# Two heads instead of three between row maxima and scores, with a reordered prologue, in a vision-tower kernel

### Which function is being tuned?

```python
def attention(x, heads, norm):              # N_HEADS = 8, c = 16 columns per head
    q, k, v = project(norm(x))              # x: 8 images x 1025 rows (class row first) x 128
    scores = einsum('bshc,bthc->bhst', q, k) / sqrt(c)
    return einsum('bhst,bthc->bshc', softmax(scores), v)

h = x @ W + position_encoding               # (8, 1024, 29) @ (29, 128)
h = concatenate([cls_tok, h], axis=1)
h = h + out_proj(attention(layernorm(h)))   # first attention
# second block on layernorm(h): another attention, then a mixture of 64 experts,
# each token sent to its top 2, hidden size 512
h = h + ffn(layernorm(h))
```

### What does the change do?

`LEAD = 2` replaces the lead of three heads everywhere. So that the maxima of head h+2 and the scores of head h lie on different partition halves, heads are stacked as (0, 2), (1, 3), (4, 6), (5, 7). The row of maxima is written and waited for once a head, one head ahead, instead of once a pair. In the prologue, the tokens and seven other loads come before the remaining 20; VectorE's memsets are split; ScalarE loads its table by a first Exp; the expert slots are cleared during the first two slots only; and the turns `pt`, `co`, `cf` run among the maxima of head 1. `ck` multiplies the same weights by 64 columns, the 16 columns repeated four times, and the reduction reads the first copy.

```diff
+LEAD = 2
+CK_COLS = 64
-WARM = {"start": 40, "e0": 2, "e1": 40, ... "cq0": 2, "cq1": 18, "pt": 1, "co": 1}
+WARM = {"start": 8, "e0": 2, "e1": 40, ... "cq0": 2, "cq1": 2}
-PROLOGUE = list(EMBED + PREPARE) + ["tm0", "tm1"]
+LATE = ("pt", "co", "cf")
+PROLOGUE = [n for n in EMBED + PREPARE if n not in LATE] + ["tm0"] + list(LATE)
+def half_of(h):
+    return h // 2 % 2
+def stack_of(h):
+    return h // 4 * 2 + h % 2
+def heads_of(p):
+    return [h for h in range(H) if stack_of(h) == p]
...
 # sync: loads
+            early = [(ident[:, :], ident_d), (wq[:, 0, :], wq1), (wk[:, 0, :], wk1), (bq[:, :], bq1), (bk[:, :], bk1)]
+            sp.dma_start(pe_t[:, :, :], pe).then_inc(s["early"], 16)
+            sp.wait_ge(s["clear"], 1)
+            sp.dma_start(xT[0:F_IN, :], x[:, 0:S]).then_inc(s["x"], 16)
+            sp.dma_start(tokw[0:F_IN, :], tokW).then_inc(s["early"], 16)
+            sp.dma_start(clst[0:1, :], cls_tok).then_inc(s["cls"], 16)
+            for dst, src in early:
+                sp.dma_start(dst, src).then_inc(s["early"], 16)
             for dst, src in loads:
                 sp.dma_start(dst, src).then_inc(s["const"], 16)
-            sp.wait_ge(s["clear"], 1)
-            sp.dma_start(clst[0:1, :], cls_tok).then_inc(s["cls"], 16)
-            sp.dma_start(xT[:, :], x[:, 0:S]).then_inc(s["x"], 16)
...
+            def maxima_rows(z, h, name):
+                sp.wait_ge(s["xfree"], z.turn(name) + 1)
+                p0 = HALF * half_of(h) + GRP
+                sp.dma_start(qst[p0:p0 + 1, stack_of(h), :].bitcast(F32),
+                             mT[:, h % 2, :].bitcast(F32)).then_inc(s["mrow%d" % (h % 2)], 16)
...
 # sync: one slot, after
+                maxima_rows(z, 1, "tm1")
                 if z.prev:
-                    sp.wait_ge(s["p2"], UNITS * z.n)
+                    scored(z, 0)
                     stack(3)
+                maxima_rows(z, 2, "tm2")
+                maxima_rows(z, 3, "tm3")
...
+                maxima_rows(z, 4, "tm4")
+                maxima_rows(z, 5, "tm5")
                 if z.nxt:
+                    scored(z, 3)
+                    stack(0, z)
+                maxima_rows(z, 6, "tm6")
                 if z.nxt:
+                    scored(z, 4)
+                    stack(1, z)
+                maxima_rows(z, 7, "tm7")
+                if z.nxt:
+                    spread_class(z.n + 1)
+                    maxima_rows(z, 0, "tm8")
+                    scored(z, 7)
                     stack(2)
...
 # sync: prologue
-            for p in range(4):
-                stack(p)
-                if p == 0:
-                    spread_class(0)
-            sp.wait_ge(s["xfree"], z.turn("tm1") + 1)
-            maxima_rows(0)
+            stack(0)
+            stack(1)
+            spread_class(0)
+            stack(2)
+            maxima_rows(z, 0, "tm0")
+            stack(3)
...
 # tensor: class keys
+                    keys = bdp[:, 1, :, :].rearrange("p i h -> p (i h)").unsqueeze(1).broadcast_to(
+                        [P, CK_COLS // (2 * H), 2 * H])
                     for c in range(NC):
-                        o = psX[:, 2 * c * H:2 * (c + 1) * H]
+                        o = psX[:, CK_COLS * c:CK_COLS * (c + 1)]
...
 # tensor: slot
-                            if h + 3 < H:
-                                maxima(n, h + 3, c, i)
+                            if h + LEAD < H:
+                                maxima(n, h + LEAD, c, i)
...
 # tensor: prologue
             pe_.wait_ge(s["minus"], 16 * H)
-            for h in range(3):
+            for h in range(LEAD):
                 for c in range(NC):
                     for i in range(2):
                         maxima(0, h, c, i)
-                if h < 2:
-                    turn_maxima(z, 0, h, "tm%d" % h)
+                    if h == 1 and c == 1:
+                        turn_maxima(z, 0, 0, "tm0")
+                    if h == 1 and c in (4, 6, 7):
+                        prepare(z, LATE[(4, 6, 7).index(c)])
...
 # scalar
-            act.wait_ge(s["const"], 16 * CONSTS)
+            act.wait_ge(s["clear"], 1)
+            act.activation(atick[:, :], atick[:, :], ACT.Exp)
+            act.wait_ge(s["early"], 16 * EARLY_CONSTS)
```

More of the change, by code:

```diff
@@ L100, in turns @@
     order = [(step(n, k), 1, n) for n in names]
-    order += [(NC * h + 1, 0, "tm%d" % (h + 2)) for h in range(H) if nxt or h + 2 < H]
+    order += [(NC * h + 1, 0, "tm%d" % (h + LEAD - 1)) for h in range(H) if nxt or h + LEAD - 1 < H]
     order += [(NC * h + 3, 0, "tv%d" % (h - 1)) for h in range(1, H)]
@@ L114, in at @@
         if name.startswith("tm"):
-            return NC * (int(name[2:]) - 2) + 1
+            return NC * (int(name[2:]) - LEAD + 1) + 1
         if name.startswith("tv") and name != "tv7":
@@ L217, in build @@
         pe_t = sb("pe_t", [P, NC, D])
-        tokw = sb("tokw", [F_IN, D])
+        tokw = sb("tokw", [P, D])
         wq = sb("wq", [P, 2, D])
@@ L237, in build @@
         zero = sb("zero", [P, SC * ROW])
-        xT = sb("xT", [F_IN, S])
+        xT = sb("xT", [P, S])
         hb = sb("hb", [P, 2, NT, D])
@@ L322, in build @@
         vtick = sb("vtick", [P, 1])
+        atick = sb("atick", [P, 1])
         consts = sb("consts", [P, 5, NT])
@@ L346, in __init__ @@
                 self.number = z.bank(name)
-        names = """const clear minus cls init zeroed attended x
+        names = """const early clear minus cls init zeroed attended x
             xfull xfree stk0 stk1 stk2 stk3 mrow0 mrow1 p1 p1u mr p2 exp av avs pd pe ut
@@ L355, in build @@
         LN_LINKS, BOTH_LINKS, QC_LINKS, R_LINKS, RUN_LINKS = 6, 9, 7, 10, 10
-        CONSTS = 27
+        EARLY_CONSTS, CONSTS = 7, 20
         Z_LINKS = 25
@@ L395, in _ @@
         def _(sp):
-            loads = [(ident[:, :], ident_d), (headmask[:, :], headmask_d), (headmaskT[:, :], headmaskT_d),
-                     (iota1[:, :], iota_d), (valid[:, :], valid_d), (pe_t[:, :, :], pe), (tokw[:, :], tokW),
-                     (wq[:, 0, :], wq1), (wk[:, 0, :], wk1), (wv[:, 0, :], wv1), (wo[:, 0, :], wo1),
+            early = [(ident[:, :], ident_d), (wq[:, 0, :], wq1), (wk[:, 0, :], wk1), (bq[:, :], bq1), (bk[:, :], bk1)]
+            loads = [(headmask[:, :], headmask_d), (headmaskT[:, :], headmaskT_d), (iota1[:, :], iota_d),
+                     (valid[:, :], valid_d), (wv[:, 0, :], wv1), (wo[:, 0, :], wo1),
                      (wq[:, 1, :], wq2), (wk[:, 1, :], wk2), (wv[:, 1, :], wv2), (wo[:, 1, :], wo2),
-                     (bq[:, :], bq1), (bk[:, :], bk1), (bv[:, :], bv1),
-                     (bo[:, :], bo1.broadcast_to([P, D])), (g1[:, :], ln1g), (c1[:, :], ln1b),
+                     (bv[:, :], bv1), (bo[:, :], bo1.broadcast_to([P, D])), (g1[:, :], ln1g), (c1[:, :], ln1b),
                      (g2[:, :], ln2g.broadcast_to([P, D])), (c2[:, :], ln2b.broadcast_to([P, D])),
                      (wrt[:, :], wr), (lower[:, :], lower_d), (b1t[:, :, :], b1), (token[:, :], token_d)]
-            assert len(loads) == CONSTS
+            assert (len(early) + 2, len(loads)) == (EARLY_CONSTS, CONSTS)
+            sp.dma_start(pe_t[:, :, :], pe).then_inc(s["early"], 16)
[5 more added lines that the diff above has]
+                sp.dma_start(dst, src).then_inc(s["early"], 16)
             for dst, src in loads:
                 sp.dma_start(dst, src).then_inc(s["const"], 16)
-            sp.wait_ge(s["clear"], 1)
-            sp.dma_start(clst[0:1, :], cls_tok).then_inc(s["cls"], 16)
-            sp.dma_start(xT[:, :], x[:, 0:S]).then_inc(s["x"], 16)
             sp.wait_ge(s["init"], 3)
@@ L425, in stack @@
                     sp.wait_ge(s["xfree"], z.turn("k1") + 1)
-                for h in (2 * p, 2 * p + 1):
+                for h in heads_of(p):
                     for src, dst, parts in ((qh, qst[:, p, :], (0, 1)), (ql, qst[:, p, :], (2,)),
@@ L429, in stack, with scored @@
                         for r in parts:
-                            p0 = HALF * (h % 2) + C * r
+                            p0 = HALF * half_of(h) + C * r
                             sp.dma_start(dst[p0:p0 + C, :].bitcast(F32),
                                          src[C * h:C * h + C, :].bitcast(F32)).then_inc(s["stk%d" % p], 16)
[L434 to L439, removed]
+            def maxima_rows(z, h, name):
[3 more added lines that the diff above has]
+                             mT[:, h % 2, :].bitcast(F32)).then_inc(s["mrow%d" % (h % 2)], 16)
+            def scored(z, heads):
+                sp.wait_ge(s["p2"], UNITS * z.n + 2 * NC * heads)
             def sp_slot(z):
@@ L565, in maxima @@
             def maxima(n, h, c, i):
-                if h % 2 == 0 and c == 0 and i == 0:
-                    pe_.wait_ge(s["stk%d" % (h // 2)], STK * (n + 1))
+                if h % 4 < 2 and c == 0 and i == 0:
+                    pe_.wait_ge(s["stk%d" % stack_of(h)], STK * (n + 1))
                 t = NC * h + c
@@ L571, in maxima @@
```

(149 more changed lines are left out.)

32 lines of the change are left out of this document (7 added, 25 removed).

### What did one profiled run look like?

One profiled execution on the slowest core, in us unless ns is written; L12 is line 12 of the kernel. 1 busy time (PEld: TensorE's weight loads), 2 busy tenths in 40 slices (PEclk: granted clock), 3 DMA queues, 4 the chain that ended last, 5 costly groups with the idle time before them and its releaser, 6 DMA issues. The chain is left out here.

```text
span 2507.1 us, 58018 instructions
## 1 busy us (share of the span) xinstructions
PE 2314.1 (92%) x18253; PEld 1282.5 (51%) x18253; DVE 1904.9 (76%) x3602; ACT 1573.8 (63%) x3212; POOL 826.7 (33%) x1142
## 2 busy tenths in 40 slices
PE   7899999999999999999999999999998599999992
PEld 3334444444444444444434444444444399999992
DVE  2778888888888887988878888888894266566565
ACT  1277777767677877677777777787776134434430
POOL 4032020425240212435120425231023455555652
PEclk8699999999999999999999999999999699999996
DMA  5332213131322212121213121221202134444446
GB/s 166 73 100 75 40 24 52 33 56 29 58 48 36 40 39 49 34 58 23 54 24 59 36 47 42 42 44 27 40 15 63 52 115 131 130 122 133 141 120 232
DMA packets 116542, 169.26 MB, mean 68 GB/s; under 512 B 32231, under 2 KB 68203, under 8 KB 116288
## 3 DMA queue, kind: packets, MB, share of 16 engines
q1 hardware_dynamic: 95488, 130.37, 23.0%
q0 software_dynamic: 20800, 35.67, 4.3%
HBM read 70.61 MB, written 60.04 MB: 52 GB/s over the span
## 5 line engine op out<-in xcount | busy, mean ns | idle before, releaser
L1094 DVE TENSOR_REDUCE mxu<-ps 128x1 f32<-128x1024 f32 x1024 | 1237.7, 1218 | 168.1 <-PE ps L573 158.3
L1015 ACT ACTIVATE pr<-ps 128x512 f32<-128x512 f32 x2048 | 1107.8, 594 | 331.9 <-PE ps L600 305.4
L573 PE MATMUL ps<-kst,qst 64*128 64x512 f32 x2048 | 781.0, 461 | 29.2 <-DVE mxu L1094 21.9
L600 PE MATMUL ps<-qst,kst 64*128 64x512 f32 x2048 | 792.3, 463 | 9.4 <-ACT pr L1015 5.2
L610 PE MATMUL psV<-pr,vt 128*32 128x256 f32 x8192 | 668.6, 399 | 0.1
L573 PEld LDWEIGHTS ps<-kst,qst 64*128 64x128 f32 x2048 | 318.5, 192 | 327.2 <-DVE mxu L1094 161.7
L600 PEld LDWEIGHTS ps<-qst,kst 64*128 64x128 f32 x2048 | 328.4, 189 | 40.3 <-ACT pr L1015 21.1
L610 PEld LDWEIGHTS psV<-pr,vt 128*32 128x32 f32 x8192 | 163.1, 109 | 352.6 <-issue 251.5
L1626 POOL TENSOR_TENSOR Ut<-vcb,Ut 128x128 f32<-128x128 f32 x128 | 53.1, 419 | 764.3 <-ACT Ut L913 764.0
L1738 POOL DMA_INDIRECT shares<-hb,oidx x256 | 256.6, 1003 | 83.5 <-issue 83.5
L886 PE MATMUL ps<-ctxT,pr 128*128 128x128 f32 x2048 | 240.2, 276 | 0.4 <-DMA ctxT<-in_w 0.2
(11 more groups left out here) (326 smaller groups left out, 2672.3 us busy)
## 6 DMA issues: line engine op xcount, KB each, us to landing
slots_in<-zero POOLq DMA_DIRECT2D x64, 264.0 KB, 3.9
N<-slots_in SPq DMA_DIRECT2D x64, 264.0 KB, 2.8
qst<-qh SPq DMA_DIRECT2D x256, 64.0 KB
kst<-kh SPq DMA_DIRECT2D x256, 64.0 KB
nT<-in_w SPq DMA_DIRECT2D x64, 256.0 KB, 2.9
ctxT<-in_w SPq DMA_DIRECT2D x64, 256.0 KB
shares<-zero POOLq DMA_DIRECT2D x36, 256.0 KB, 2.9
qst<-ql SPq DMA_DIRECT2D x128, 64.0 KB
```

The source lines that it names most:

```text
L573: pe_.matmul(ps[:, BANKS + 2 * (t % 2) + i, :], qst[half, h // 2, c * P:(c + 1) * P], kst[half, h // 2, 512 * i:512 * i + 512], start=True ...
L600: pe_.matmul(ps[:, z.bank((t, i)), :], kst[half, h // 2, c * P:(c + 1) * P], qst[half, h // 2, 512 * i:512 * i + 512], start=True, stop=Tr ...
L1015: act.activation(pr[:, t % 4, 512 * i:512 * i + 512], ps[:, z.bank((t, i)), :], ACT.Exp, scale=SCALE).then_inc(s["exp"], 1)
L1094: dve.tensor_reduce(mxu[:, w, h, c, 0:1], ps[:, first:first + 2, :].rearrange("p b s -> p (b s)"), AX_X, ALU.max).then_inc(s["p1u"], 1)
```

### How long did it take before?

| | |
|---|---|
| median of 3 runs | 2504.97 us (2503.22 to 2514.6) |
| profiled execution, its own time | 2508.84 us |
| its span | 2507.1 us |
| PE busy (TensorE matmul) | 2314.1 us, 92% |
| DVE busy (VectorE) | 1904.9 us, 76% |
| ACT busy (ScalarE) | 1573.8 us, 63% |
| granted TensorE clock, mean | 0.955 |
| row-maximum reductions, L1094 | x1024, 1218 ns each |
| first scores (L600) start at | 108.11 us |

### What was expected?

The prediction took TensorE to bound the slots and a chain the prologue. 10 + 9 - 3 + 10 = 26 us off the prologue and 8 us net off the slots gave 2471 us, range 2446 to 2490 us.

### What happened to the run time?

The kernel now needs 1.7% less time.

The kernel after takes 2466.5 us (median of 4 runs, 2462.76 to 2467.98), the kernel before 2509.0 us (median of 4 runs, 2503.22 to 2514.6): 0.9827 of it, 95% interval 0.9806 to 0.9848, or 42.5 us less.

The account below looks back on a forecast made before the run.

Parts of the forecast that it names:

- a shorter chain ahead of the first scores: Prologue: every microsecond taken off before the first scores at 108.1 us comes off the end; 26 us in all.
- The tokens loaded first: Prologue start: tokens issued at about 3.5 us instead of 13.8, so the first matmul starts some 10 us sooner.
- The three class turns moved behind the first head's maxima: Prologue, class queries to first maxima: 9 us goes, about 3 us come back as gaps among head 1's maxima.
- The third head of maxima: Prologue, 97.9 to 108.1 us: this head's maxima go, saving 10 us.
- the saved table load: Prologue, ScalarE: counts for little, since 40 filler matmuls behind the embedding last about as long as the norm beside them.
- The 26 us: Prologue sum: 10 for the start, 9 less 3 for the class turns, 10 for the third head.
- the wider class keys: Slots: 5 to 15 us cost if nothing hides it, 15 to 30 us back from the clock; net gain 8 us.
- The row from which the prediction took its hint: Slots: clock at 0.82 in the window of the first slot's class keys; fuller products might keep it up.
- What the falls cost: Slots: if fuller products keep the clock up, 1 to 2 us a slot come back, 15 to 30 us.
- The way to the slower side: Slots: delayed row idles TensorE about 0.5 us in each of 128 heads, giving back 60 us, ending at 2535; slower 0.06.

### Why was the prediction right, and where its terms were off?

The prediction was 2471 us, a gain of 34 us of which 26 were to come from the prologue and 8 from the slots. The kernel takes 2466.5 us: 0.9827 of before, 0.9806 to 0.9848. The time came out nearer than the gain, which is 42.5 us: the prediction started from the 2505.0 us that stood for before at the time, and beside the new kernel before took 2509.0.

**The main cause is a shorter chain ahead of the first scores.** They start at 80.2 us instead of 108.1, and the slots are bound by TensorE at either start (95% busy between first and last scores), so that 27.9 of the 41.3 us between the profiled spans lie there. From the last scores to the end it is 582 us in both.

**The tokens loaded first** were put at 10 us. TensorE's embedding starts at 12.0 us instead of 20.8, 8.8 us sooner. With the tokens and the class row alone moved behind the other loads again the kernel took 2476.0 us instead of 2466.5, and the first scores came 8.7 us later.

**The three class turns moved behind the first head's maxima** were put at 9 us, less 3 given back as gaps. The stretch from the class queries to the first maxima went from 10.0 to 0.5 us, and sixteen reductions take 23.4 us with the turns among them and 20.5 us without: 2.9 us of gaps. With these turns alone put in front again the first scores came 5.2 us later and the kernel took 2470.1 us, 3.6 more, which by the medians' intervals alone isn't clear of noise.

**The third head of maxima** was put at 10 us. Its reductions of 1.22 us each (1.27 us from one to the next) bound the prologue at half clock, and a head put back as duplicate work took 10.0 us. The kernel then took 2472.7 us, 6.2 us more, with its first scores 8.3 us later; in that execution the chain ahead was 1.8 us shorter, with 6.8 us less at half clock in it, and a gap of some 2 us between the 8.3 us and the medians stays open.

**The reason given for leaving the saved table load out held only in part.** It was that 40 filler products last as long as the norm beside them. From the first embedding matmul to the first transpose of the normalized rows it took 15.1 us before and 13.5 us after: before, the fillers ended last; after, they took 8.8 us instead of 11.1, with less of them at half clock, and the norm ended last, without the table load of 1.28 us that stood in front of it. The class-key products took 1.0 us more in the prologue, 3.2 instead of 2.2 us. That is the clock and not their width: all of them fell into a stretch at half clock, where with 16 columns they took 3.2 us too. Larger was a gap that the prediction had overlooked: before, TensorE and VectorE waited for each other at each of the two places between heads where the maxima are turned, and the first two heads took 23.7 us (74.1 to 97.9 us), though sixteen reductions 1.27 us apart are 20.3 us. Those gaps are gone, so that the new gaps of 2.9 us are no net loss. The 26 us became 27.9: 8.8 us at the start, 9.5 between class queries and maxima, 10.6 in the maxima (34.0 us before, 23.4 after), less 1.0 in the stretches between.

**The term that was mis-sized is the wider class keys.** The prediction weighed a cost of 5 to 15 us against a gain of 15 to 30 us from the clock, and took 8 net. The cost isn't there: one product takes 277 ns instead of 257 from start to end, but at full clock the next one starts 0.11 us after it with 16 columns and with 64. The gain is smaller than that allowance and all of it stays. That 8 came as near to the measured 12.9 us as it did is partly luck, since a cost and a gain that were both put too high offset each other. The slots went from 1816.8 to 1803.9 us, 12.9 us. With the class keys alone narrow again the kernel took 2479.4 us instead of 2466.5 and the slots 1817.0 us; with the embedding products narrow as well it was 2478.6 and 1816.5 us. So the class keys carry all of the slots' gain, and the shorter lead with its transfers none of it on balance. The clock is the way by which the width pays: 10 of 19 falls to 1.2 GHz stood behind class-key turns before, and none after, and with the class keys alone narrow again ten of the fifteen stretches from one class-key turn in the slots to the next have such a fall and were 13.6 us longer together than in the kernel after, and the five without one 0.4 us shorter. The row from which the prediction took its hint, 0.82 of the clock from 170 to 180 us, was a poor witness: TensorE waited 2.2 us in that window for a stacking transfer, and with both widenings but the old lead and transfers that fall stayed. In the new order the wait is gone, and there the narrow class keys alone do bring the fall back, with TensorE busy for 10.00 of 10 us and 0.83 of the clock.

**What the falls cost was priced too high.** The prediction put 1 to 2 us a slot on them; it was 0.8. Full price would be half of the time at half clock, if TensorE alone set the time. The slots had 88.8 us at half clock before and 37.8 after, with what reached in from the prologue, and these 51.0 us brought 12.9 us, about a quarter. The class keys alone brought 13.1 us for 34.1 us, 0.38 of it. That other engines' work covers the rest (VectorE is 84% busy in the slots, ScalarE 75%) is likely and not shown. The embedding's products, widened to 128 zero-filled partitions, are a second kind, of which the prediction said nothing. The widening took six falls away and moved the median by nothing that the runs can tell (2478.6 against 2479.4 us), but three other falls stood in that kernel in their place; where 6.8 us at half clock at the embedding were the only ones from one class-key turn to the next, they cost 2.0 us.

The Trainium skill, in "TensorE: Matmul & The Clock Gate", section "What's actually happening", says that the clock follows how busy TensorE has been lately. The trace agrees only if "busy" isn't read from the instruction records: in the window from 380 to 390 us of the kernel before TensorE is busy for 10.00 of 10 us and the granted clock is 0.91, with a turn of 16-column products in it.

**The way to the slower side did not come.** It was that the row of maxima, written one head ahead by a queue full of stacking transfers, would hold up the scores by 0.5 us a head, 60 us in all. The slots' longest groups of TensorE's waits in the kernel after (for whom, us in total, times, longest) have no wait for the row among them. The kernel after first, then what answers to it in the kernel before:

```profile
PE ps L601 <- DVE mxu L1122: 20.0, 46, 1.3
PE ps L601 <- issue: 7.6, 2, 3.8
PE ps L761 <- POOLq L1685: 7.4, 7, 1.6
PE ps L675 <- DVE ql L1211: 7.4, 14, 0.6
...
PE ps L573 <- DVE mxu L1094: 19.2, 43, 1.2
PE ps L573 <- issue: 4.2, 2, 2.2
PE ps L573 <- DMA kst<-kl: 2.2, 1, 2.2
```

The wait for the reductions is the same, and the one stall by a stacking transfer, 2.2 us, is gone. The two waits called "issue" have no releaser in the profile. They stand where the loop over the slots jumps back, four slots apart (they end at 757.8 and 1223.6 us), with TensorE and VectorE idle together; they grew by 3.4 us in all, and why isn't known. So the shorter lead costs the slots nothing on balance, as 1816.5 us with both widenings undone against 1816.8 before shows.

### What carries over to other kernels?

Where a software pipeline runs ahead of its consumer, every stage of lead is filled once in the prologue at the speed of the slowest engine there, and is worth about that: here 10 us for a head in the trace (6.2 in the medians), since six steps were still time enough for the row's way through ScalarE and a transfer. Ask of the first loads in which order the chain needs them before asking how fast they are. In a stretch bound by TensorE, look for the small products just ahead of each fall of the granted clock; widening one is free if the products still start as close together (0.11 us apart here at 16 and at 64 columns). Price a fall below half its length, 0.3 to 0.4 of it here, and count all falls again in the new trace: taking one kind away was worth 13 us, and taking the other away nothing, as others came in its place.

### What did the runs show of the hardware?

- Products of 128 rows of weights against 16 and against 64 columns (32-bit) both start 0.11 us apart at the full clock and 0.21 us apart at half clock.
- Falls of the granted clock to 1.2 GHz came behind 10 of the 15 turns of 16-column products in the slots before, nine of them with no idle time of TensorE between the turn's start and the fall (from 380 to 390 us it was busy for 10.00 of 10); with 64 columns behind none of 15 in the kernel after, nor in the three runs that kept both widenings there, and behind one of 15 in the kernel before with both products widened, where TensorE was idle for more than 2 of 10 us.
- 29-partition embedding products had falls at 6 of their 7 turns in the slots, both in the kernel before and in the one with both products narrow again; in these six turns TensorE waited 0.9 us for VectorE, in the seventh not at all. Over 128 partitions, three quarters of them zeros, the six turns had the same wait and no fall.
- With the class keys narrow, a fall of 3.4 us behind them that was the only one up to the next class-key turn made that stretch 1.1 to 1.3 us longer (eight cases in two runs); one of 6.8 us at the embedding made it 2.0 us longer (three cases).
